# Cross attention on one core: the maxima subtracted by one 512-column product per tile in place of four 128-column products

## What was changed

The selector `sel` goes, and with it the product for each slab. ScalarE now writes the transposed maxima four times, each copy scaled per partition by a column of the constant `selin` (-1 on the rows of slab n, 0 elsewhere), into the four slabs of `topD`. One product of a 32x128 block of ones with the 512 columns of `topD` then writes a whole bank, at the start of a phase for each of its two row groups; the transposed scores accumulate on it.

```diff
-        sel = sb("sel", [128, SLABS, 128], bf16)
+        onesb = sb("onesb", [128, 128], bf16)
-        topT = sb("topT", [128, 2, 128], bf16)
+        topD = sb("topD", [128, 2, SLABS, 128], bf16)
-        x_topp, x_topt, x_topc = signal("x_topp", 4), signal("x_topt"), signal("x_topc")
+        x_topp, x_topt, x_topc = signal("x_topp", 4), signal("x_topt"), signal("x_topc", SLABS)
 ...
-                def minus_max(u, j, n):
+                def minus_max(u, j):
                     r = slice(ROWS * j, ROWS * (j + 1))
-                    eng.matmul(ps[:, j, n * 128:(n + 1) * 128], sel[r, n, :], topT[r, u % 2, :], start=True, stop=False)
+                    eng.matmul(ps[:, j, :], onesb[r, :], topD[r, u % 2, :, :].rearrange("p n q -> p (n q)"),
+                               start=True, stop=True)
 ...
                     return eng.matmul(ps[:, j, n * 128:(n + 1) * 128], kT[r, b, n, :], qT[r, b, n, :],
-                                      start=False, stop=True)
+                                      start=False, stop=True, skip_group_check=True)
 ...
+                    if active(X_ST):
+                        for j in theirs:
+                            minus_max(u, j)
                     for n in range(SLABS):
                         if active(X_S):
                             for j in mine:
                                 a = score(s, j, n)
                         if active(X_ST):
-                            for j in theirs:
-                                minus_max(u, j, n)
                             for j in theirs:
                                 z = score_T(u, j, n)
 ...
-            eng.activation(sel[:, :, :], bc(selin[:, :].unsqueeze(2), [128, SLABS, 128]), ACT.Copy).then_inc(setup_a, 1)
+            eng.activation(onesb[:, :], ident[:, :], ACT.Identity, scale=0.0, bias=1.0).then_inc(setup_a, 1)
 ...
-                    eng.activation(topT[:, s % 2, :], ps[:, BIN, 384:512], ACT.Copy).then_inc(x_topc.sem, 1)
+                    for n in range(SLABS):
+                        eng.activation(topD[:, s % 2, n, :], ps[:, BIN, 384:512], ACT.Copy,
+                                       scale=selin[:, n:n + 1]).then_inc(x_topc.sem, 1)
```

## The program it belongs to

```python
q, k, v = proj(layernorm(x), Wq, bq), proj(ctx, Wk, bk), proj(ctx, Wv, bv)   # 32 x 16 heads x 128 x 8
q, k = rotary(q), rotary(k)
attn = jnp.einsum('bhqd,bhkd->bhqk', q, k) * 8 ** -0.5
attn_w = jax.nn.softmax(attn, axis=-1)
x = x + jnp.einsum('bhqk,bhkd->bhqd', attn_w, v) @ Wo.T + bo
```

## Where the time went without the edit

| | |
|---|---|
| median of 3 runs | 1039.98 us (1038.76 to 1045.75) |
| the profiled execution's own time | 1039.04 us |
| its span | 1037.3 us |
| TensorE matmul busy in the span | 957.3 us (92%) |
| VectorE busy | 887.9 us (86%) |
| ScalarE busy | 639.5 us (62%) |
| GpSimd busy | 567.8 us (55%) |
| mean granted TensorE clock | 0.991 |

### Profiler output for the unedited kernel

How to read it: one execution, slowest core, us unless ns; L and a number is a source line. 1 busy time by engine, 2 the same in 40 slices (tenths; PEclk the granted TensorE clock), 3 DMA queues, 4 the chain that set the end, 5 groups by cost and what they waited for, 6 DMA issues and landing times.

```text
span 1037.3 us, 32761 instructions
## 1 busy us (share of the span) xinstructions
PE 957.3 (92%) x12390; PEld 834.7 (80%) x12390; DVE 887.9 (86%) x2021; ACT 639.5 (62%) x1291; POOL 567.8 (55%) x616
## 2 busy tenths in 40 slices
PE   4999999999969999999999899789999999998998
PEld 3888889888747777777777799667777777777998
DVE  3688888888589999999999677699999999997775
ACT  2344444444447777777777666477777777775664
POOL 2444444444257766666667333376766666664553
PEclk9999999999989999999999999899999999999999
DMA  7100100000000000000000000000000000000011
GB/s 215 47 3 3 33 8 3 3 3 3 3 2 1 2 3 1 2 2 2 2 2 2 12 2 2 21 1 2 2 2 2 2 2 3 1 2 1 22 33 32
DMA packets 17754, 12.60 MB, mean 12 GB/s; under 512 B 4884, under 2 KB 16064, under 8 KB 17600
## 3 DMA queue, kind: packets, MB, share of 16 engines
q1 hardware_dynamic: 17600, 10.50, 3.7%
HBM read 8.40 MB, written 2.10 MB: 10 GB/s over the span
## 4 chain that ended last, share of the span: by engine, by line
PE 37%; POOL 37%; issue 21%; DVE 3%; ACT 1%; SPq 1%; DMA 0%; POOLq 0%; DVEq 0%
POOL t L1344 19%; POOL rn L1353 18%; PE ps L656 7%; PE ps L397 5%; PE ps L446 5%; PE ps L352 4%; PE ps L343 4%; PE ps L671 4%; PE ps L394 2%; PE ps L633 1%; PE ps L641 1%; PE ps L416 1%; PE ps L422 1%; DVE top L967 0%; PE ps L596 0%
## 5 line engine op out<-in xcount | busy, mean ns | idle before, releaser
L1344 POOL TENSOR_TENSOR t<-raw,tab 128x512 f32<-128x512 f32 x128 | 195.6, 1548 | 99.8 <-ACT raw L798 89.7
L1353 POOL TENSOR_TENSOR rn<-ssc,nhalf 128x16 f32<-128x16 f32 x64 | 187.8, 2934 | 82.0 <-DVE ssc L1101 81.9
L710 ACT ACTIVATE probX<-ps 128x1024 f32<-128x1024 f32 x64 | 65.5, 1024 | 123.2 <-PE ps L352 123.2
L798 ACT ACTIVATE raw<-ps 128x1024 f32<-128x1024 f32 x64 | 65.6, 1024 | 116.4 <-PE ps L490 116.4
L488 PE MATMUL ps<-wr,hr 128*128 128x512 f32 x192 | 87.1, 454 | 39.7 <-issue 25.8
L656 PE MATMUL ps<-hTf,w 128*128 128x128 f32 (+1 forms) x768 | 98.6, 278 | 0.0
L1223 DVE SCALAR_TENSOR_TENSOR hid<-ps,b,gate 128x128 f32<-128x128 f32 (+1 forms) x192 | 58.6, 342 | 41.7 <-PE ps L656 38.9
L352 PE MATMUL ps<-qT,kT 32*128 32x128 f32 x1024 | 91.9, 296 | 0.0
L1374 POOL TENSOR_TENSOR rstd<-ve,nhalf 128x1 f32<-128x1 f32 x64 | 36.1, 565 | 100.8 <-DVE ve L1203 100.8
L656 PEld LDWEIGHTS ps<-hTf,w 128*128 128x128 f32 (+1 forms) x768 | 88.1, 179 | 0.0
L1288 POOL TENSOR_TENSOR kT<-kraw,tabx 128x512 f32<-128x512 f32 x32 | 40.5, 1267 | 86.5 <-ACT kraw L718 86.5
(11 more groups left out here) (134 smaller groups left out, 2753.0 us busy)
## 6 DMA issues: line engine op xcount, KB each, us to landing
out_dram<-x_all SPq DMA_DIRECT2D x8, 256.0 KB, 2.3
wqkv<-L_ffn_wqkv_dram SPq DMA_DIRECT2D x2, 768.0 KB, 7.1
w<-L_ffn_w_dram SPq DMA_DIRECT2D x2, 341.0 KB
x_all<-x_dram SPq DMA_DIRECT2D x1, 512.0 KB, 5.5
y_all<-ctx_dram SPq DMA_DIRECT2D x1, 512.0 KB, 6.7
wol<-L_ffn_wo_dram SPq DMA_DIRECT2D x2, 256.0 KB, 4.4
x_all<-x_dram SPq DMA_DIRECT2D x1, 256.0 KB, 3.5
y_all<-ctx_dram SPq DMA_DIRECT2D x1, 256.0 KB, 4.0
```

What stands on the lines that cost most here:

```text
L1344: eng.tensor_tensor(w[:, :, :, dst], r[:, :, :, src], bc(tab[:, 1:4:2, dst].unsqueeze(2), [128, 2, HL, H2]), ALU.mult)\
L1353: eng.tensor_tensor(rn[:, b, :], ssc[:, b, :], nhalf[:, :], ALU.pow).then_inc(l_rn.sem, 1)
```

## Expected

TensorE was taken to set the pace in cross attention; 0.24 us saved in each of 64 phases gives 15.4 us, with ScalarE's added copies about covered by idle time. Expected 1024 us, between 1019 and 1032.

## Measured

Change in run time: -1.3%.

| | before | after |
|---|---|---|
| median | 1040.8 us (1038.76 to 1045.75) | 1028.36 us (1026.49 to 1029.98) |
| ratio to before, 95% interval | | 0.9873 [0.9833, 0.9913] |
| the profiled execution's own time, and its span | 1039.04 and 1037.3 us | 1027.34 and 1025.5 us |
| TensorE, VectorE, ScalarE busy in the span | 957.3, 887.9, 639.5 us | 934.7, 888.7, 666.8 us |
| mean granted TensorE clock | 0.991 | 0.992 |

The kernel became 12.4 us faster by the medians. The forecast gave "faster by over 1%" a chance of 0.78, and that is what came, though the interval reaches to 0.9913. On two more chips the changed kernel was measured again, at 0.9869 [0.9844, 0.9893] and 0.9863 [0.9848, 0.9878] of the kernel before.

A forecast was written before the change was run, and what follows sets the result against it.

The forecast's parts named there:

- faster by over 1%: Whole kernel: the outcome given chance 0.78, against 0.17 for within 1% and 0.05 for slower by over 1%.
- The saving of a phase: TensorE's score phases in cross attention: four rounds' maximum products, 0.48 us, become one 512-column product, 0.23 us, saving 0.24 us.
- each round of product and score: TensorE score phase: maximum product plus two-pass fp32 score, repeating every 0.34 us, four times a phase; product put at 0.12 us.
- The copies on ScalarE: Before the second exponential: three more copies a sample, 0.82 us, about covered by 1.08 us idle; little should reach TensorE.
- The feared loss: Copies delay value copy and second exponential, TensorE waits: 26 us lost against 15 won, 1051 us; slower by over 1%: 0.05.
- The sum: Cross attention: 0.24 us saved in each of 64 phases, two for each of 32 samples, giving 15.4 us.
- the forecast that VectorE would not bind: Cross attention stretch: VectorE would rise from 82% to about 88% busy and still not bound it.

## Looking back

### Why the prediction was right, and what it left out

**What the time came from.** One sample enters cross attention per step. TensorE sets the step, which fell from 7.98 to 7.51 us. In each of a step's two score phases one 512-column product, which takes 0.22 us of its row group, replaced four 128-column products among the scores. These took 0.12 us each: 0.06 for their columns and 0.06 for a gap behind them, between the two passes of the score that follows. The columns cost the same as before (4 x 0.06 against 0.22 us); what went are the four gaps: 0.24 us a phase, 15.2 us over 32 samples. The kernel became 12.4 us faster by the first medians, and 13.1 and 13.2 us on two other chips.

**The saving of a phase (forecast 0.24 us): right.** The phase took 1.21 us in place of 1.43, and the step 0.47 us less. The reason was left vague, though: the forecast put 0.12 us of each round of product and score to the maximum product and did not ask why a product of 128 columns should take that long. With the four old products put side by side ahead of the scores, and nothing else changed but their start and stop marks, they took 0.24 us together, one gap was left behind the last, and the kernel took 1030.15 us. So most of the gain, 0.345 of 0.475 us a step, comes from where the products stand, and only the rest from the single wide product. The block-diagonal operand alone, with the products back between the scores, took 1040.93 us and gained nothing. Two products of 256 columns between the scores took 0.11 to 0.12 us each, no more than one of 128 columns, and left no gap: a product of 256 columns between the scores is paid for its columns alone, one of 128 also for its place.

The records of the weight loads agree that the gap is a load that the short product is too short to hide. In the kernel before, the load for the score's first pass starts with the product (156.63 us) and that for the second only 0.12 us later (156.75), though the product holds the row group for 0.06 us; the second pass starts at 156.86. Behind a product of 256 or 512 columns the passes follow at 0.11 us. No run changed the load alone, so this is argued, not shown. The Trainium skill's "TensorE: Matmul & The Clock Gate" (section "LDWEIGHTS (loading the stationary operand)") gives the time of a load by its columns; for 128 of them its formula gives 107 ns, an estimate from that page, and a product of 128 columns is then too short to cover such a load. This case's 0.05 to 0.06 us of extra gap behind products of 128 columns, and its absence behind 256 columns, agree with it.

**The copies on ScalarE (forecast: covered by idle time): right.** Added to the kernel before without any saving on TensorE, three copies changed nothing in the time (1040.80 us, ratio 1.0003 [0.9993, 1.0013]) and used 0.77 of the 1.08 us of idle time. In the changed kernel the idle time before the second exponential is zero, yet three copies more lengthened the step by only about 0.08 us. The feared loss, all 0.82 us of the copies in each sample, was far off because no product waits for that exponential before the next step.

**The sum (15.4 us): too high by 2 to 3 us, since it treated all phases alike.** First, in three steps VectorE also prepares weights (0.95, 1.75 and 0.62 us), and these steps gained 0.54 us together in place of 1.43: 0.9 us lost (0.7 in another recording). TensorE waited 2.2 us for VectorE's row maxima there, 1.4 in the kernel before. Cutting that work into small pieces brought most of these steps to 7.56 us, so VectorE was the limit there; 88% busy on average hid it, and the forecast that VectorE would not bind was wrong for these steps. By the start of local attention the gain, counted from the first sample, was 14.0 to 14.2 us in three recordings of the changed kernel. Second, in the first samples of local attention VectorE's product took 1.79 and 2.22 us in place of 1.22 in two samples, when GpSimd had started its own first: the gain fell by 1.95 us, 1.4 of them at these products. In another recording of the same kernel the collision was missing and nothing was lost, so this loss varies from execution to execution and belongs to no part of the change. It needs the order of two starts that differ by 0.1 to 0.6 us, and that goes with the granted clock at this point: in twelve recordings of this kernel and its variants the collision was missing in the four whose clock averaged 0.79 over the 8 us around it, and there in the eight with 1.00. No run set the clock, so that it decides the order is a firm pattern and not an experiment.

The Trainium skill's "GPSIMD Engine Reference" (section "1. Specifications") says that GpSimd shares its SBUF interfaces with VectorE and contends with instructions of two SBUF inputs. The trace agrees: VectorE's product with two SBUF inputs took up to 2.33 us instead of 1.22 beside GpSimd.

**What stays open.** Why the timed runs of the changed kernel spread further (1023.9 to 1030.8 us on one chip) than those of the kernel before (1038.0 to 1043.5 us) was not settled; the collision explains up to 2.4 us of it.

### What to carry to other kernels

Where TensorE sets the pace, look at the distance between starts in a row group, not at record lengths: a 128-column bf16 product between fp32 products cost 0.12 us, as much as one of twice the columns, and half of that when the short ones stood together. Work added to another engine is free as long as it ends before that engine's next wait would have ended (0.77 us used of 1.08 cost nothing in the plain steps). Before multiplying a saving by all steps, list the steps in which another engine does extra work: there the saving ends at that engine's slack, which was some 0.3 us a step here although VectorE's idle time summed to 0.9.

### What the runs showed of the hardware that was not expected

- Four bf16 products of 128 columns in a row took 0.24 us, 0.06 each; one between fp32 scores 0.12, half of it as a gap behind it; one of 256 columns between them 0.11 to 0.12; one of 512 columns 0.22. Only behind 128 columns was there a gap.
- The order of starts decides who pays when VectorE and GpSimd work in SBUF together: VectorE's 128x1024 product took 1.22 us when it started first and 1.8 to 2.3 when GpSimd had started 0.03 to 0.6 us earlier, about the rest of GpSimd's product longer. With starts within 0.03 us of each other it was either.
- A copy with a scale per partition in a row of four was recorded at 0.375 us each, but the four together at 1.14 us, 0.25 to 0.29 apart; the single copy took 0.27.
